# Cross-attention and quantised FFN on one core: 32x32 turns on VectorE, clamps on ScalarE, split row halves for keys and values

### What is the reference?

```python
def _L0_xattn_ref(query, key_value, Wq, bq, Wk, bk, Wv, bv, Wo, bo):   # 16 heads of 16 channels
    q = (query @ Wq + bq).reshape(B, Nq, H, D).transpose(0, 2, 1, 3)
    k = (key_value @ Wk + bk).reshape(B, Nkv, H, D).transpose(0, 2, 1, 3)
    v = (key_value @ Wv + bv).reshape(B, Nkv, H, D).transpose(0, 2, 1, 3)
    attn = jnp.clip(jnp.einsum('bhqd,bhkd->bhqk', q, k) * scale, -CLAMP, CLAMP)
    attn = jax.nn.softmax(attn, axis=-1)
    x = jnp.einsum('bhqk,bhkd->bqhd', attn, v).reshape(B, Nq, Cq)
    return x @ Wo + bo

def _L0_ffn_ref(x, clip_x, clip_down, w_gate, w_up, w_down):   # scales from the maximum over all of x
    xq = _act_fake_quant(x, clip_x[0])
    gate = jnp.einsum('bsh,ih->bsi', xq, _weight_fake_quant(w_gate))
    up = jnp.einsum('bsh,ih->bsi', xq, _weight_fake_quant(w_up))
    h = _act_fake_quant(jax.nn.silu(gate) * up, clip_down[0])
    return jnp.einsum('bsi,hi->bsh', h, _weight_fake_quant(w_down))

x = x + _L0_xattn_ref(_layernorm(x), ctx_768, ...)     # x (32, 128, 256), ctx (32, 128, 192), float32
x = x + _L0_ffn_ref(_layernorm(x), ...)
```

### Which lines change?

TensorE no longer turns the weighted values back nor the heads: the weighing writes each head in a 32x32 block, and VectorE turns the blocks twice, before and after the division, with Wo's rows loaded in the order that results. All four score banks now leave PSUM through a Relu of the negated value on ScalarE, and one Exp over two banks follows; the clamps on VectorE are gone. The last 64 context channels are loaded twice, to both halves of the partitions: the keys use rows 0 to 63 of TensorE, the values rows 64 to 127, in matmuls that follow each other directly. The biases of keys and values leave the matmuls: the first is added by ScalarE with the masks, the second goes through Wo once and is added with the output bias. The weight scales and conversions of the FFN move to other steps.

```diff
-            "A": [("OT", -2, "dve_attn", 1, 1), ("PV", -1, "act_o", 1, 1)],
-            "B": [("T2", -1, "act_neg", 2, 1), ("Q", 1, "act_q", 1, 1), ("WO", -2, "dve_x1", 1, 1)],
-            "C": [("T3", -1, "act_neg", 2, 2), ("V", 0, "act_v", 1, 1), ("T0", 0, "act_exp", 4, 1)],
-            "D": [("K", 1, "act_km", 2, 2), ("AT", -2, "act_at", 1, 1), ("XT", 2, "act_xt", 1, 1), ("T1", 0, "act_exp", 4, 2)],
+            "A": [("PV", -1, "dve_o", 1, 1)],
+            "B": [("T2", -1, "act_neg", 4, 3), ("Q", 1, "act_q", 1, 1), ("WO", -2, "dve_x1", 1, 1)],
+            "C": [("T3", -1, "act_neg", 4, 4), ("V", 0, "act_v", 1, 1), ("T0", 0, "act_neg", 4, 1)],
+            "D": [("XT", 2, "act_xt", 1, 1), ("K", 1, "act_km", 2, 2), ("T1", 0, "act_neg", 4, 2)],
...
-                rows = Wo.rearrange("(c k w p) n -> c w p k n", c=2, k=2, w=2)
+                rows = Wo.rearrange("(c k v e d) n -> c e v d k n", c=2, k=2, v=2, e=2)
                 for c in range(2):
-                    for w in range(2):
-                        at = 64 * w + 32 * c
-                        eng.dma_start(wo[at:at + 32, :, :], rows[c, w]).then_inc(s["wo_in"], 16)
+                    for e in range(2):
+                        for v in range(2):
+                            at = 64 * c + 32 * e + 16 * v
+                            eng.dma_start(wo[at:at + 16, :, :], rows[c, e, v]).then_inc(s["wo_in"], 16)
...
-                eng.dma_start(ctx[b.par][0:CK2, 1:2, :], src[:, P:CK, :].rearrange("o c t -> c o t")) \
-                   .then_inc(s[f"ctx{b.par}_in"], 16)
+                for half in (0, CK2):
+                    eng.dma_start(ctx[b.par][half:half + CK2, 1:2, :], src[:, P:CK, :].rearrange("o c t -> c o t")) \
+                       .then_inc(s[f"ctx{b.par}_in"], 16)
...
-            def project_keys(b):
+
+
+            def project_keys_and_values(b):
                 n = b + 1
-                if not n.there():
-                    return
-                tenant(b, "K", "D")
-                eng.wait_ge(s[f"ctx{n.par}_in"], n.pair_count(32, 32))
+                if n.there():
+                    tenant(b, "XT", "D")
+                    eng.wait_ge(s[f"ctx{n.par}_in"], n.pair_count(48, 48))
+                if b.there():
+                    tenant(b, "V", "C")
+                    if b.i is None and b.c == 0:
+                        eng.wait_ge(s["wv_in"], 32)
                 for c in range(KC):
-                    eng.matmul(BANK_D[:, c * P:(c + 1) * P], wk[:, 0, c * P:(c + 1) * P],
-                               ctx[n.par][:, 0, :], start=True, stop=False)
-                    mm = eng.matmul(BANK_D[:, c * P:(c + 1) * P], wk[0:CK2 + 1, 1, c * P:(c + 1) * P],
-                                    ctx[n.par][0:CK2 + 1, 1, :], start=False, stop=True)
-                mm.then_inc(s["pe_k"], 1)
+                    half = slice(c * P, (c + 1) * P)
+                    if b.there():
+                        eng.matmul(BANK_C[:, half], ctx[b.par][:, 0, :], wv[:, 0, half], start=True, stop=False)
+                    if n.there():
+                        eng.matmul(BANK_D[:, half], wk[:, 0, half], ctx[n.par][:, 0, :], start=True, stop=False)
+                        keys = eng.matmul(BANK_D[:, half], wk[0:CK2, 1, half], ctx[n.par][0:CK2, 1, :],
+                                          start=False, stop=True)
+                    if b.there():
+                        values = eng.matmul(BANK_C[:, half], ctx[b.par][CK2:P, 1, :], wv[CK2:P, 1, half],
+                                            start=False, stop=True)
+                if n.there():
+                    keys.then_inc(s["pe_k"], 1)
+                if b.there():
+                    values.then_inc(s["pe_v"], 1)
...
+            def spread_bias():
+
+                eng.wait_ge(s["dve_bias"], 1)
+                for k in range(KC):
+                    mm = eng.matmul(BANK_A[:, k:k + 1], bv_turned[:, k].rearrange("o j r -> o (j r)"), ones[0:1, 0:1],
+                                    start=True, stop=True)
+                mm.then_inc(s["pe_bias"], 1)
+                eng.wait_ge(s["wo_in"], 128)
+                eng.wait_ge(s["dve_bias"], 4)
+                for k in range(KC):
+                    mm = eng.matmul(BANK_A[:, 0:C], bv_wide[:, k, :], wo[:, k, :], start=(k == 0), stop=(k == KC - 1))
+                mm.then_inc(s["pe_bias"], 1)
...
-            def project_values(b):
-                if not b.there():
-                    return
-                tenant(b, "V", "C")
-                if b.i is None and b.c == 0:
-                    eng.wait_ge(s["wv_in"], 16)
-                eng.matmul(BANK_C[:, 0:C], ctx[b.par][:, 0, :], wv[:, 0, :], start=True, stop=False)
...
-            def turn_back(b):
-                m = b - 2
-                if not m.there():
-                    return
-                tenant(b, "OT", "A")
-                wait(eng, s["act_o"], m.count())
-                for w in range(4):
-                    mm = eng.transpose(BANK_A[:, w * P:(w + 1) * P], oT[:, w, :], ident[:, :])
-                mm.then_inc(s["pe_ot"], 1)
-
-            def turn_heads(b):
-                m = b - 2
-                if not m.there():
-                    return
-                tenant(b, "AT", "D")
-                wait(eng, s["dve_attn"], m.count())
-                flat = attn[:, :, :].rearrange("p h d -> p (h d)")
-                for c in range(KC):
-                    mm = eng.transpose(BANK_D[:, C + c * P:C + (c + 1) * P], flat[:, c * P:(c + 1) * P], ident[:, :])
-                mm.then_inc(s["pe_at"], 1)
...
+                strips = BANK_A[:, :].rearrange("p (k n v t) -> p k v n t", k=2, n=4, v=2)
                 for w in range(4):
                     for j in range(4):
-                        mm = eng.matmul(BANK_A[32 * j:32 * j + 32, w * P:(w + 1) * P], vaug[m.par][:, head(w, j), :],
-                                        pT[w][:, j * P:(j + 1) * P], start=True, stop=True)
...
             def step(b):
                 scores(b)
-                turn_back(b)
                 turn_scores(b, b - 1, 2, "T2", "B")
                 turn_scores(b, b - 1, 3, "T3", "C")
-                project_keys(b)
+                turn_rows(b)
                 project_queries(b)
-                project_values(b)
+                project_keys_and_values(b)
                 if b.i is None and B <= b.c < B + 3:
                     turn_weights(2 * (b.c - B) + 1)
-                turn_heads(b)
-                turn_rows(b)
                 weigh(b)
                 if b.i is None and B <= b.c < B + 3:
                     turn_weights(2 * (b.c - B))
                 project_out(b)
                 if b.i is None and b.c == 0:
-                    keep_busy(BANK_A, ones[:, :], wq[:, :, :].rearrange("p k c -> p (k c)"), 2)
+
+                    eng.wait_ge(s["dve_init"], 3)
+                    keep_busy(BANK_A, ones[:, :], wq[:, :, :].rearrange("p k c -> p (k c)"), 1)
+                    spread_bias()
...
+            def negatives(b, w, bank):
+
                 if b.there():
                     wait(eng, s["pe_t"], b.count(4, w + 1))
                     wait(eng, s["pe_pv"], (b - 1).count())
-                    eng.activation(pT[w][:, :], bank[:, :], ACT.Exp).then_inc(s["act_exp"], 1)
-
-            def negatives(b, w, bank):
-
+                    eng.activation(pT[:, w, :], bank[:, :], ACT.Relu, scale=-1.0).then_inc(s["act_neg"], 1)
+
+            def exps(b, half):
                 if b.there():
-                    wait(eng, s["pe_t"], b.count(4, w + 1))
-                    wait(eng, s["pe_pv"], (b - 1).count())
-                    eng.activation(pT[w][:, :], bank[:, :], ACT.Relu, scale=-1.0).then_inc(s["act_neg"], 1)
-
-            def exps_of_negatives(b, w):
-                if b.there():
-                    wait(eng, s["act_neg"], b.count(2, w - 1))
-                    eng.activation(pT[w][:, :], pT[w][:, :], ACT.Exp, scale=-1.0).then_inc(s["act_exp"], 1)
+                    ws = slice(2 * half, 2 * half + 2)
+                    wait(eng, s["act_neg"], b.count(4, 2 * half + 2))
+                    eng.activation(pT[:, ws, :], pT[:, ws, :], ACT.Exp, scale=-1.0).then_inc(s["act_exp"], 1)
...
-                    for e in range(2):
-                        eng.activation(km[n.par][:, :, e, :], halves(BANK_D), ACT.Copy, scale=evenodd[:, e:e + 1]) \
-                           .then_inc(s["act_km"], 1)
-                exps_of_negatives(m, 2)
-                exps_of_negatives(m, 3)
+                exps(m, 1)
...
-                    eng.copy(attnT[:, :, :], BANK_D[:, C:].rearrange("p (k t) -> p k t", k=KC)) \
-                       .then_inc(s["act_at"], 1)
...
-                    wait(eng, s["pe_pv"], m.count())
-                    wait(eng, s["pe_ot"], (m - 1).count())
-                    eng.copy(oT[:, :, :].rearrange("p w t -> p (w t)"), BANK_A[:, :]).then_inc(s["act_o"], 1)
```

(213 more changed lines are left out.)

52 lines of the change are left out of this document (24 added, 28 removed).

### What did one profiled run look like?

The page is one execution under the profiler, slowest core; times in us unless marked ns, Lnnn a source line. Parts: engine busy times, 40 slices in busy tenths (PEclk is TensorE's granted clock), DMA queues, the critical chain, the costliest instruction groups (busy, mean ns, idle before and its releaser), DMA issues.

```text
span 403.0 us, 10979 instructions
## 1 busy us (share of the span) xinstructions
PE 375.1 (93%) x3614; PEld 282.9 (70%) x3614; DVE 343.5 (85%) x614; ACT 277.8 (69%) x592; POOL 187.6 (47%) x330
## 2 busy tenths in 40 slices
PE   7789989999999999999999999999858999997895
PEld 3578878888888888888888888887644343333553
DVE  1898899989999888999889999888664799996996
ACT  2497667766677666777666777666764989965990
POOL 6543555455564454655455554413240666650333
PEclk9999999999999999999999999999999999999999
DMA  8800000110000100000100000000000000000344
GB/s 237 254 24 26 25 24 23 33 36 23 23 23 24 36 31 23 23 23 29 32 30 23 23 11 21 13 11 0 2 2 0 2 0 0 2 0 2 106 156 159
DMA packets 19753, 15.47 MB, mean 38 GB/s; under 512 B 2320, under 2 KB 19472, under 8 KB 19728
## 3 DMA queue, kind: packets, MB, share of 16 engines
q1 hardware_dynamic: 18624, 14.16, 11.5%
q10 hardware_dynamic: 1104, 0.99, 0.9%
HBM read 10.95 MB, written 4.19 MB: 38 GB/s over the span
## 4 chain that ended last, share of the span: by engine, by line
PE 67%; DVE 16%; ACT 7%; issue 5%; DMA 2%; SPq 1%; POOL 0%; DVEq 0%; ACTq 0%
PE ps_g L488 12%; PE ps_g L463 8%; PE ps_g L501 8%; PE ps_s L476 7%; PE ps_g L409 6%; PE ps_g L440 4%; PE ps_g L393 3%; PE ps_g L395 3%; PE ps_g L419 3%; PE ps_g L420 3%; DVE HMAX L1047 3%; PE ps_g L586 2%; DVE mx L874 2%; PE ps_g L451 2%; DMA X<-in_x 2%
## 5 line engine op out<-in xcount | busy, mean ns | idle before, releaser
L889 DVE SCALAR_TENSOR_TENSOR sp<-ps_s,mc 128x1024 f32<-128x1024 f32 x64 | 75.0, 1211 | 0.1
L874 DVE TENSOR_REDUCE mx<-ps_s 128x16 f32<-128x2048 f32 x32 | 72.6, 2267 | 0.2 <-DVE sigq L1000 0.2
L488 PE MATMUL ps_g<-consts_sb,sp 128*128 128x128 f32 x512 | 66.5, 273 | 2.1 <-DVE sp L889 2.1
L649 ACT ACTIVATE pT<-ps_g 128x512 f32<-128x512 f32 x64 | 34.7, 594 | 43.2 <-PE ps_g L488 43.2
L488 PEld LDWEIGHTS ps_g<-consts_sb,sp 128*128 128x128 f32 x512 | 58.7, 141 | 6.5 <-issue 3.5
L642 ACT ACTIVATE pT<-ps_g 128x512 f32<-128x512 f32 x64 | 34.7, 595 | 30.5 <-PE ps_g L488 30.5
L813 POOL TENSOR_TENSOR vareps<-mv,eps_sb 128x1 f32<-128x1 f32 x32 | 6.2, 195 | 93.3 <-DVE mv L966 93.3
L917 DVE TENSOR_SCALAR pT<-pT 128x512 f32<-128x512 f32 x64 | 31.2, 490 | 15.4 <-ACT pT L642 12.4
L853 POOL TENSOR_TENSOR Hb<-Hb,upc 128x512 f32<-128x512 f32 x23 | 29.9, 1311 | 29.6 <-ACT upc L761 29.6
L476 PE MATMUL ps_s<-km,qT 32*128 32x256 f32 x512 | 36.7, 400 | 0.5 <-ACT qT L677 0.3
L463 PE MATMUL ps_g<-wo,attnT 128*128 128x256 f32 x128 | 36.1, 405 | 0.7 <-ACT attnT L690 0.6
(11 more groups left out here) (138 smaller groups left out, 844.7 us busy)
## 6 DMA issues: line engine op xcount, KB each, us to landing
X<-in_x SPq DMA_DIRECT2D x32, 128.0 KB, 2.1
out<-y SPq DMA_DIRECT2D x16, 256.0 KB, 2.4
ctx<-in_ctxT SPq DMA_DIRECT2D x32, 64.0 KB, 1.8
ctx<-in_ctxT SPq DMA_DIRECT2D x32, 32.0 KB, 2.0
wd_f<-in_w_down SPq DMA_DIRECT2D x1, 704.0 KB, 5.6
wg_f<-in_w_gate SPq DMA_DIRECT2D x1, 640.0 KB, 6.6
wu_f<-in_w_up SPq DMA_DIRECT2D x1, 640.0 KB, 6.1
wk<-in_Wk ACTq DMA_DIRECT2D x1, 256.0 KB, 3.1
```

What stands on the lines that cost most here:

```text
L488: mm = eng.transpose(bank[:, j * P:(j + 1) * P], sp[:, w, j * P:(j + 1) * P], ident[:, :])
L649: eng.activation(pT[w][:, :], bank[:, :], ACT.Relu, scale=-1.0).then_inc(s["act_neg"], 1)
L874: eng.tensor_reduce(mx[:, :, :], ps_s[:, :, :].rearrange("p w (j t) -> p w j t", j=4), AX.X, ALU.max).then_inc(s["dve_max"], 1)
L889: eng.scalar_tensor_tensor(out=sp[:, ws, :].rearrange("p w (j t) -> p (w j) t", j=4), in0=ps_s[:, ws, :].rearrange("p w (j t) -> p (w j) t ...
```

### What were the times without the change?

| | before |
|---|---|
| time, median of 3 | 406.34 us |
| profiled execution: time, span | 404.85 us, 403.0 us |
| busy share PE / DVE / ACT / POOL | 93% / 85% / 69% / 47% |
| granted TensorE clock | 0.995 of full speed |
| the chain that ended last, by engine | PE 67%, DVE 16%, ACT 7%, issue 5% |

### What happened to the run time?

Change in run time: +1.6%.

The kernel became slower: 414.44 us median of 4 (411.34 to 421.0) against 406.66, ratio 1.0164, 95% interval 1.0087 to 1.024. The four executions order by the granted TensorE clock: 411.34 us at 0.978, 412.94 at 0.972, 415.94 at 0.961, 421.0 at 0.945. So the 16 us between the two profiles are more than the 8 us between the medians.

What follows compares the result with a forecast made beforehand. The prediction took TensorE to set the pace before, at 8.57 us a step, and VectorE after the change; 406.3 - 12 (steps) - 2 (end of attention) + 1 (first steps) = 393 us, between 384 and 404 us.

Steps and rivals of the forecast that it cites:

- 12 over all 31: Attention periods between first and last batch: each a little under the old step, 0.4 us times 31, 12 us saved.
- +1 us: First steps: the bias work and the earlier need of Wo cost about 1 us.
- TensorE comes to 7.9 us, keys and values stay even: Attention step: TensorE falls to about 7.9 us without its turns; hiding one 64-row part, about 0.44 us, offsets the switches.
- four switches of 0.1: Keys and values on TensorE: switching between 64-row and full matmuls costs an estimated 0.1 us, four times a step.
- VectorE becomes the limit at 8.1 to 8.2 us: Attention step: VectorE loses two 0.505 us clamps, gains two turns and perhaps 0.3 us of waits, and sets the pace.
- 2 us saved: End of attention: the 3.01 us wait for converted down weights mostly goes, as they are scaled a step earlier.
- The named way to slower: VectorE's block turns cost twice the clamp's pace per column: its step 9.0 us, kernel about 418 us; slower had chance 0.09.

### Why was the prediction wrong?

The prediction was 393 us (384 to 404), faster; the kernel took 414.44 us against 406.66, slower by a ratio of 1.0164. VectorE takes one row maximum per batch, which marks the steps. In the profiled execution, whose span was 16.0 us longer than before, the start up to the sixth row maximum cost 17.9 us where the prediction had 1, the steps behind it gained 2.8 us where it had 12 over all 31, and the rest after the last one lost 0.9 us where it had 2 saved.

- **Main cause: the start, which the prediction put at +1 us.** The first row maximum came 8.3 us later than before and the next five steps took 9.6 us longer. With the key bias turned a few steps later and the scaling of the gate and up weights moved into stretches where VectorE and ScalarE had room, and nothing else changed, the kernel took 404.46 us (ratio to before 0.9953, 0.993 to 0.9976). So, from ratio to ratio, about 8.6 us of loss were order, not work.
- **First half of it, the bias of the keys.** Ahead of the first layer norm statistics VectorE had a wait for a tiny TensorE result (0.85 us of matmuls) that stood behind TensorE's warm-up: the statistics came at 8.91 us instead of 4.22. Turning that bias later alone brought the first row maximum from 22.9 to 17.8 us and the ratio to 1.0077, which is not yet clear of the noise; with the weight scales already moved, it brought the row maximum from 21.1 to 17.5 us and the ratio from 1.0108 to 0.9953. The prediction had priced the bias work by its size, not by what stood behind it in the queues. TensorE's first projections ran at half clock (1.91 us against 1.06 before); that stayed when the bias was moved.
- **Second half, the weight scales.** ScalarE's blocks of 2.48 us were moved to the ends of steps 2 and 3, just ahead of the Relu that hands a PSUM bank to the queries. TensorE waited 2.18 and 2.46 us. The blocks stood ahead of that Relu before, too, at the ends of steps 0 and 1, and cost 0.47 us and nothing, since the keys ran between; with the new order the queries come first. Moving the blocks alone took the waits away and the five periods from 52.5 to 45.5 us; with the bias already moved, it took the ratio from 1.0077 to 0.9953. The prediction read the move of the scales only at the end of the attention.
- **The clock added to the second half in the profiled execution.** Behind the second wait the granted clock fell from 2.4 to 1.2 GHz (0.50 in 68 to 72 us). The kernel with the bias moved alone, which had the same two waits and whose clock stayed up, took 56.4 us for six periods against 61.4: 4.9 us. The Trainium skill, "TensorE: Matmul & The Clock Gate", section "Part 1: The HAM clock gate", says that the clock is set by how busy the engine has been recently; the trace agrees in part: the falls stand behind idle TensorE, but waits as long left the clock up in the other kernel. How much of the 1.6% is clock in a typical execution was not measured; with the clock up, the five periods took 48.3 us with the two waits and 45.0 without them.
- **"TensorE comes to 7.9 us, keys and values stay even": failed.** The chain still ran through TensorE at 8.38 to 8.54 us a step. The turning back and the turning of the heads did go, but keys and values took 2.02 us with the split against 1.76 before (0.89 and 0.87), and the queries waited 0.2 us for their bank in every other step. The prediction had the two halves hide one of two 64-row parts, 0.44 us, and pay for it with four switches of 0.1, estimated from the bfloat16 down projection. The switches were about that; the overlap hid nothing. In float32 the two halves do start together (0.01 us apart), but a half's second pass follows 0.21 us after its first, where full-row passes take 0.11 us. With keys and values alone put back on all 128 rows (zeros in the unused half of the weights) they took 1.85 us, a step 8.31 us instead of 8.47, and the kernel 408.05 us. The Trainium skill, "TensorEngine Tiling (Array Packing)", section "Overview", puts the theoretical speedup at a contraction of 64 or less at up to 2 times; no gain is seen here.
- **"VectorE becomes the limit at 8.1 to 8.2 us": nearly right, but hidden.** With the full rows the chain of waits runs through VectorE, at 8.31 us. The two turns measured 0.71 and 0.45 us where 0.5 to 0.6 and 0.3 to 0.4 were estimated. So the step could save 0.26 us, not 0.4; as changed it saved 0.11.
- **The end: "2 us saved" failed.** The wait for the converted down weights was 3.01 us before and 2.85 after: the scaling had moved a step earlier, but VectorE's conversion still stood at the end of the same step.
- **The named way to slower**, VectorE's turns at twice the clamp's pace per column, did not come, but it was not far: both turns took 1.16 us, where the clamp's pace (0.505 us for 512 columns) gives 0.76 and twice that 1.52. The 9.0 us a step that the prediction put beside it doubles its rounded-up estimates of the turns; twice the clamp's pace itself would give about 8.7 to 8.8, an estimate from 0.505 us.

With the bias later, the scales in idle stretches and full rows, and the turns, the clamps on ScalarE and the value bias kept, the kernel took 400.12 us (0.9857, 0.9829 to 0.9885): the core of the change was good for about 6 us, and the parts beside it cost about 12.5, from ratio to ratio. Even then the first row maximum comes 1.8 us later than before. A part of that is ScalarE, which issued nine loads instead of five ahead of its first work and so left TensorE waiting 2.04 us for the first copied rows; the rest stays open.

### What carries over to other kernels?

A small operation costs what stands behind it in the in-order queues: for each one that is moved, ask which wait it now precedes, above all at the start, where every engine hangs on one chain, and ahead of an instruction that frees a buffer. Ask it again of those that stay when the order of the others changes: a 2.5 us block on ScalarE cost TensorE 0.47 us with the keys ahead of the queries and 2.2 to 2.5 us without. Idle stretches in the trace (VectorE had 10 us before its first row maximum) are the place for such blocks. Price the packing of matmuls in the data type and pass count of the kernel at hand, and check in the trace how far apart the passes start.

### What did the runs show of the hardware that was not expected?

- Two 64-row float32 matmuls on the two halves of TensorE's rows ran side by side, but their second passes started 0.21 us after the first, about twice the 0.11 us of full-row passes: no gain.
- The changed kernel took 411.34 to 421.0 us, in the order of its granted clock (0.978 to 0.945); the kernel before stayed within 406.04 to 407.65.
- After waits of TensorE of 2.2 and 2.5 us the granted clock fell to 0.50 in one kernel's profile and stayed at 1.00 in another's; the difference was 4.9 us over six steps.
- VectorE's 32x32 turn of 128x512 float32 from PSUM took 0.71 us, of 128x256 in SBUF 0.45 us.
